# Where two small tables lie during a sort, and when the attention's weights and keys are fetched

### What is the reference?

```python
edge_index = jnp.stack([src, dst])
# L0: 4 layers; m = silu(silu([h[row],h[col]] @ w1 + b1) @ w2 + b2), summed by row, then a node MLP
x = _layernorm(x + _L0_gnn_ref(x, edge_index, ...), axis=-1)
# L1: attention; q = x @ Wq; k, v from x[dst], edge_attr_9, the weights Cqk, Cv and an MLP of edge_attr_64
x = _layernorm(x + _L1_gnn_ref(x, edge_attr_64, edge_attr_9, ..., edge_index), axis=-1)
# L2: messages silu(silu([x[src],x[dst],edge_attr_16] @ W1 + b1) @ W2 + b2), summed by dst, node MLP
x = _layernorm(x + _L2_gnn_ref(x, edge_index, edge_attr_16, ...), axis=-1)
# L3: normalised graph convolution
x = _layernorm(x + _L3_gnn_ref(x, edge_index), axis=-1)
```

### What does the change do?

The iota row and the triangular mask of the sort are kept in bank 2 of PSUM (the mask's tile in SBUF is gone; the iota in SBUF is kept, and copied once). The weights of the attention are now loaded by the scalar engine's queue (the largest) and the sync engine's ahead of the output product of L0, and so are its keys; the node rows that need the layer norm are stored between the layer norm and the transposition. The same bytes are moved by the same number of DMAs.

```diff
-        earlier = ts("earlier", [P, P])
+        iota_ps, earlier = bank[2][:, 0:P], bank[2][:, P:2 * P]
...
-            dve.tensor_tensor(oh_hi[j][:], node_iota[:, 0:NB].unsqueeze(1).broadcast_to([P, W, NB]),
+            dve.tensor_tensor(oh_hi[j][:], iota_ps[:, 0:NB].unsqueeze(1).broadcast_to([P, W, NB]),
                               hi8[:, bass.ds(i * W, W)].unsqueeze(2).broadcast_to([P, W, NB]), ALU.is_equal)
-            dve.tensor_tensor(oh_lo[j][:], node_iota[:].unsqueeze(1).broadcast_to([P, W, P]),
+            dve.tensor_tensor(oh_lo[j][:], iota_ps.unsqueeze(1).broadcast_to([P, W, P]),
                               lo8[:, bass.ds(i * W, W)].unsqueeze(2).broadcast_to([P, W, P]), ALU.is_equal).then_inc(digits.sem, 1)
...
-            dve.tensor_scalar(earlier[:], node_iota[:], lane[:, 0:1], None, ALU.is_lt)
+            dve.tensor_copy(iota_ps, node_iota[:])
+            dve.tensor_scalar(earlier, node_iota[:], lane[:, 0:1], None, ALU.is_lt)
...
-                        ins = dve.scalar_tensor_tensor(tied[:, t, :], node_bc[j][:, t * P:(t + 1) * P], nodec[:, t:t + 1], earlier[:],
+                        ins = dve.scalar_tensor_tensor(tied[:, t, :], node_bc[j][:, t * P:(t + 1) * P], nodec[:, t:t + 1], earlier,
                                                        ALU.is_equal, ALU.mult, accum_out=ties[j][:, t:t + 1])
```

```diff
         net.close()
+        deg = sb("deg", [P, NB])
...
+        def weights1_act():
+            act.dma_start(wq[:], L1_Wq).then_inc(loaded.sem, 16)
+            for half, C in enumerate((L1_Cqk, L1_Cv)):
+                o = slice(half * 128, (half + 1) * 128)
+                for s in range(S):
+                    act.dma_start(cw[(s % 2) * D:(s % 2 + 1) * D, s // 2, o], C[:, s, :]).then_inc(loaded.sem, 16)
+            loaded.n += 16 * (1 + 2 * S)
+        def weights1_sp():
+            loaded.at(sp.dma_start(wo1[:], L1_W_out), 16)
+            loaded.at(sp.dma_start(wself[:], L1_W_self), 16)
+            loaded.at(sp.dma_start(gamma[:], rows(L1_gamma)), 16)
+            loaded.at(sp.dma_start(beta[:], rows(L1_beta)), 16)
+            sp.wait_ge(done.sem, done.n)
+            sp.nop(nofuse=True)
+            loaded.at(sp.dma_start(nodeT[0:1].rearrange("(a b) -> a b", a=1), no_node[:]), 16)
+        def x_rows_sp():
+            for k in range(2):
+                loaded.at(sp.dma_start(xr2[:, k * D:(k + 1) * D].rearrange("(b p) f -> p b f", p=P), xn[:]), 16)
+        step(dve.memset(no_node[:], -2.0))
+        weights1_act()
+        weights1_sp()
+        keyt_d = kr[0]
+        keys_pe("d", done.n)
+        keys_dve("d", keyt_d)
+        keys_sp("d", keyt_d)
         summed_up = sig("x_added")
...
         layernorm(xn)
-        deg = sb("deg", [P, NB])
+        x_rows_sp()
         transpose_nodes(xn, xT)
...
-        keyt_d = kr[0]
-        keys_pe("d", done.n)
-        keys_dve("d", keyt_d)
-        keys_sp("d", keyt_d)
-        step(dve.memset(no_node[:], -2.0))
-        weights1_sp()
+        sp.wait_ge(loaded.sem, loaded.n)
+        sp.wait_ge(features_out.sem, features_out.n)
+        sp.nop(nofuse=True)
         join()
```

More of the change, by code:

```diff
@@ L1386, in build, with t1 @@
         net.close()
+        deg = sb("deg", [P, NB])
+        ctx1 = ctx.enter_context(ExitStack())
+        def t1(name, shape, dt=F32):
+            return ctx1.enter_context(nc.sbuf_tensor(name, shape, dt))
+        wq = t1("wq", [D, H * HD])
+        cw = t1("cw", [P, KC, OKV])
+        wo1 = t1("wo1", [P, D])
+        wself = t1("wself", [D, D])
+        gamma = t1("gamma", [P, D])
+        beta = t1("beta", [P, D])
+        qtab = hT
+        attall = t1("attall", [P, TILES["d"] * H])
+        no_node = t1("no_node", [1, 1])
+        xcc = ptab[0:D, 0:CHN]
+        def weights1_act():
[23 more added lines that the diff above has]
+        keys_sp("d", keyt_d)
         summed_up = sig("x_added")
```

### What did one profiled run look like?

How to read it: one execution, slowest core, us unless ns; L and a number is a source line. 1 busy time by engine, 2 the same in 40 slices (tenths; PEclk the granted TensorE clock), 3 DMA queues, 4 the chain that set the end, 5 groups by cost and what they waited for, 6 DMA issues and landing times. The chain is left out here.

```text
span 17022.3 us, 184073 instructions
## 1 busy us (share of the span) xinstructions
PE 9571.5 (56%) x46241; PEld 7545.6 (44%) x46242; DVE 5815.2 (34%) x14092; ACT 1424.6 (8%) x2535; POOL 8520.6 (50%) x8276
## 2 busy tenths in 40 slices
PE   2004611487555555655555667888998455666232
PEld 1004500244454454544445555666666354555222
DVE  7004600000333233323323333444444762333222
ACT  0000000233000000100010000000000000000000
POOL 5662177300665465455646654555555004554666
PEclk6555555788666666667666768999999566777555
DMA  1002311233111111111111114666666221111111
GB/s 45 12 13 72 100 43 29 69 117 109 39 39 39 45 39 38 33 51 38 39 35 39 40 36 127 174 172 175 173 174 168 67 67 39 43 43 35 24 22 22
DMA packets 818892, 1141.33 MB, mean 67 GB/s; under 512 B 245287, under 2 KB 442295, under 8 KB 817333
## 3 DMA queue, kind: packets, MB, share of 16 engines
q1 hardware_dynamic: 368706, 611.18, 12.4%
q0 software_dynamic: 277888, 340.47, 8.8%
q10 hardware_dynamic: 172146, 187.95, 3.3%
HBM read 939.74 MB, written 199.09 MB: 67 GB/s over the span
## 5 line engine op out<-in xcount | busy, mean ns | idle before, releaser
L1085 POOL DMA_INDIRECT gx_l<-xr,gi_l x4160 | 4269.6, 1026 | 5217.1 <-DVE gi_l L1169 4012.3
L1191 DVE TENSOR_TENSOR aggT_l<-aggT_l,psum 64x128 f32 x4160 | 1160.6, 279 | 3775.6 <-issue 1553.6
L1565 PE MATMUL psum<-cw,xa 128*128 128x256 f32 (+1 forms) x8320 | 2203.9, 408 | 35.0 <-issue 31.6
L1565 PEld LDWEIGHTS psum<-cw,xa 128*128 128x128 f32 (+1 forms) x8320 | 1501.5, 196 | 681.3 <-issue 533.8
L1553 POOL DMA_INDIRECT wkv<-wtab,ei x832 | 869.8, 1045 | 911.8 <-issue 582.8
L1242 PE MATMUL psum<-ptab,oht 128*128 x6656 | 1029.4, 309 | 522.3 <-issue 465.2
L718 POOL DMA_INDIRECT slots_d<-rows_d,row_d x806 | 821.2, 1019 | 931.9 <-DVE rows_d L731 644.1
L1242 PEld LDWEIGHTS psum<-ptab,oht 128*128 128x128 f32 x6656 | 972.4, 226 | 577.2 <-issue 576.5
L705 POOL DMA_INDIRECT slots_s<-rec_s,row_s x806 | 933.3, 1158 | 489.2 <-issue 485.8
L1123 PE MATMUL psum<-b,onesb 3*128 3x512 bf16 x520 | 261.8, 504 | 1591.7 <-ACT h_l L1148 1267.1
L2123 POOL DMA_INDIRECT gx_l<-xr,gi_l x832 | 830.9, 999 | 499.4 <-issue 255.0
(11 more groups left out here) (340 smaller groups left out, 12534.3 us busy)
## 6 DMA issues: line engine op xcount, KB each, us to landing
shb<-shT SPq DMA_DIRECT2D x1872, 128.0 KB
kr<-keyrow_s SPq DMA_DIRECT2D x416, 256.0 KB
gx_l<-xr,gi_l POOLq DMA_INDIRECT x4992
wtab<-eo ACTq DMA_DIRECT2D x152, 512.0 KB
vtab<-kv ACTq DMA_DIRECT2D x208, 256.0 KB
v_in<-vtab SPq DMA_DIRECT2D x104, 512.0 KB, 3.3
hT<-noderow SPq DMA_DIRECT2D x101, 512.0 KB
kr<-keyrow_d SPq DMA_DIRECT2D x208, 128.0 KB
```

Source lines behind the costliest of these rows:

```text
L1085: pool.indirect_dma_start(gx[j][:, c_, :], None, xr, bass.IndirectOffsetOnAxis(ap=gi[j][:, c_:c_ + 1], axis=0)).then_inc(rows_in[j].sem, 16)
L1191: ins = dve.tensor_tensor(a, a, sums(j, h), ALU.add)
L1565: ins = pe.matmul(bank[2 + p][:, t % 2 * OKV:(t % 2 + 1) * OKV], xa[j][0:n_, c, t * P:(t + 1) * P], cw[0:n_, c, :], start=c == 0, stop=c = ...
```

### How long did it take before?

| | before |
|---|---|
| median of 3 runs | 17027.61 us |
| the profiled execution | 17024.08 us |
| its span | 17022.3 us |
| TensorE (PE) busy | 9571.5 us, 56% |
| VectorE (DVE) busy | 5815.2 us, 34% |
| GpSimd (POOL) busy | 8520.6 us, 50% |
| ScalarE (ACT) busy | 1424.6 us, 8% |
| mean granted TensorE clock | 0.694 |

### What happened to the run time?

Change in run time: +0.14%.

The change made the kernel a little slower. Against the kernel before on the same chip, 42 runs each, the time went from 17026.27 us to 17046.46 us (medians), a ratio of 1.0014 with a 95% interval of 1.0008 to 1.0021. The profiled execution after took 17045.38 us.

What follows compares the result with a forecast made beforehand. The prediction took GpSimd's scatters, which slow the placing loop, to be what matters in the sort; 186 us there plus 25 us at the attention gave 17027.6 - 211 = 16817, say 16820 us, range 16770 to 17020.

Steps and rivals of the forecast that it cites:

- VectorE's operations keep their length with a PSUM operand: In the sort: a VectorE operation on 320 elements takes 0.49 us with a PSUM operand or with two SBUF operands.
- GpSimd's standstill of 143 us is VectorE's doing and goes away: Counting loop: VectorE's two-SBUF-input operations block GpSimd's scatter for 143.41 us; with the iota in PSUM it is let through.
- The scatters would end at 1215 us: First scatters: 806 at 1.28 us from 157 us end at 1189, taken as 1215 us, 209 us earlier.
- The counting loop would stay at 1.4 us a turn: Counting loop of the sort: unstated assumption that its turns keep their speed beside the freed scatters.
- the strongest way to slower: Counting loop falls to 67 us a turn until scatters end near 1240 us; sort ends near 2110, time 17070 us.
- A microsecond of slow placing turns is replaced by 7.3/67 of one: Placing loop: turns go from 67 to 7.3 us once scatters end, so the sort ends 209 x 0.89 = 186 us earlier.
- All of the sort's end carries through: After the sort: second scatter and edge MLP start from its end, so all of the 186 us is kept.
- The early fetch gives 25 us: Attention: 29.7 us of keys, weights and stores go behind other work, less 1 us barrier and about 4 us for keys.
- a GpSimd that stays blocked: Sort: GpSimd is not let through, only the attention's 25 us remain, and the time is 17003 us.
- the slowed counting loop: Sort: counting falls to 67 us a turn beside the scatters; with the 25 us regained the time is 17070 us.

### Why was the prediction wrong?

The forecast was 16820 us with a range of 16770 to 17020, against 17026.27 before; measured were 17046.46 us. The sort by destination has two loops of 101 turns: the counting loop with 8 matmuls a turn, then the placing loop with 26.

The main cause of the outcome is this: while GpSimd issues its scatters back to back, TensorE's signals reach the other engines at about 2.8 us per matmul, and the change took away the one thing that had spared the counting loop from that. With the sort's two tables in PSUM and nothing else changed, the kernel took 16825.29 us against 16799.78 us (ratio 1.0023, 1.0009 to 1.0038); with GpSimd made to pause between its scatters, and all else as in the kernel after, it took 15773.34 us (ratio 0.9385, 0.9370 to 0.9399).

- *VectorE's operations keep their length with a PSUM operand.* Right: 1.21 to 1.22 us for 1024 elements either way, and the placing loop takes 7.2 to 7.3 us a turn with either kind of table.
- *GpSimd's standstill of 143 us is VectorE's doing and goes away.* Right for this loop: the longest scatter went from 143.41 us to 1.18 us, and the last one started at 1277.9 us instead of 1423.5 us. The Trainium skill, page "SBUF — State Buffer", section "Who interferes with whom", has the rule: a VectorE instruction with two SBUF inputs contends with a GpSimd instruction that reads SBUF, one with at most one does not (outside the 2-port modes). The traces agree: 143.41 us in the kernel before, 143.3 us with the tables back in SBUF and only the early fetch kept, at most 1.18 us in the three kernels with the iota in PSUM and scatters back to back beside the counting. The standstill is no necessity of the operands, however: with iota back in SBUF for the counting loop alone, and the rest as in the kernel after, no scatter took over 3.06 us and the two engines alternated.
- *The scatters would end at 1215 us.* Mis-sized: the last began at 1277.9 us. They followed at 1.28 us in most places, but with stretches at 1.38 to 1.40 us and longer gaps between, 1.40 us on average.
- *The counting loop would stay at 1.4 us a turn.* This is the step that failed. It was not written as a term of the sum but taken for granted; it appeared only as the strongest way to slower, and that came out in kind (counting slowed until the scatters end, the sort's end moved later). Its time of 17070 us was near by a cancellation: it put a counting turn at 67 us instead of 22.4 and the scatters' end at 1240 us instead of 1278, so it had 86 counting turns left instead of 48, 53 us too much, and the scatters' end 38 us too early. I had discounted it on the ground that the loop issues no DMA of its own. That was no ground: the delay is in TensorE's signals. A counting turn has 8 matmuls and took 22.4 us; with every matmul done twice it took 44.8 us; a placing turn of 26 took 72.8 us in the kernel before, and a turn of the edge MLP with 16 took 44.8 us beside the second scatters of both kernels. All four are 2.8 us per matmul; as each matmul has its own weight load, 1.4 us per TensorE instruction fits as well. Two placing turns of the kernel before:

```profile
427.16 0.37 DVE L620 TENSOR_TENSOR chosen<-psum,oh_hi 128x200 f32<-128x200 f32 x1 [66.66 <-issue]
499.99 0.37 DVE L620 TENSOR_TENSOR chosen<-psum,oh_hi 128x200 f32<-128x200 f32 x1 [67.30 <-remote]
572.87 0.37 DVE L620 TENSOR_TENSOR chosen<-psum,oh_hi 128x200 f32<-128x200 f32 x1 [67.45 <-remote]
```

- *A microsecond of slow placing turns is replaced by 7.3/67 of one.* Right by itself, but with counting slowed the exchange is another. In the kernel before, counting was over in 143 us, and the 1088 us from the first tie operation of the placing loop (335.3 us) to the last scatter held some 16 placing turns, worth 16 x 7.3 = 117 us later on. In the kernel after, the 1100 us from the start of counting to the last scatter held some 50 counting turns, worth 50 x 1.4 = 70 us. So after the last scatter the kernel before had 2041 - 1424 = 617 us of sort left, the kernel after 2091 - 1278 = 813 us. The scatters ended 146 us earlier and 196 us more was left: 50 us lost.
- *All of the sort's end carries through.* Right: +50.5 us there, +50.4 us at the start of the second scatters, +55 us at the first products of L0.
- *The early fetch gives 25 us.* Right in the trace, 26 us. With it alone the kernel took 16756.85 us against 16762.23 us, ratio 0.9994 (0.9981 to 1.0007), which neither shows nor denies it.

Sum of what happened: +55 - 26 = +29 us against the measured 20 us (14 to 36 us by the interval). Between the two traces the four layers of L0 also differ by -26 us and all that follows the first copy of the query product by +18 us. The sum leaves both out: runs of one and the same kernel spread over 95 us and more here, and nothing ties these two to the change.

The time stayed within 0.3% of that before, which had been given 0.29. Two of the cases named beforehand lie there, a GpSimd that stays blocked (17003 us) and the slowed counting loop (17070 us); it was the second.

The gain was there to be had. With the counting loop's iota in SBUF and the placing loop's tables in PSUM the kernel took 16633.51 us (ratio 0.9929, 0.9914 to 0.9944): GpSimd advanced at the pace of the counting turns, 1.41 us a scatter, and TensorE's signals came in time.

What stays open: by what path scatters hold up TensorE, whether its matmuls end late or only their signals, and what in the pace decides. Every run here is one whose span and granted clock were recorded; whether the recording has a part in the delay wasn't tried. The average pace alone doesn't decide: in 100 us of counting the kernel after ran 66 scatters and 5 slow turns, the kernel with the counting loop's iota in SBUF 67 scatters and 66 turns. Both stretches, in that order (length, then busy us (xinstructions) of TensorE, its weight loads, VectorE, ScalarE and GpSimd, clock, DMA share, GB/s; a turn has 8 matmuls):

```profile
350.00:450.00 100.00, 1.88 (x40) 1.50 (x40) 7.49 (x10) 0.00 (x0) 63.42 (x66) 0.50 0.02 1
230.00:330.00 100.00, 24.66 (x528) 19.63 (x528) 95.23 (x133) 0.00 (x0) 79.78 (x67) 0.50 0.02 1
```

In the first, GpSimd issued runs of scatters 1.28 us apart and between them was itself held to 1.40 us and more; in the second, VectorE held it to 1.41 us. That would fit something shared that drains one scatter per 1.40 us and stays full once GpSimd outruns it, but no run separates this from other paths. A pause in the second scatters wasn't tried. That holding the scatters back until after the sort gave nothing (ratio 0.9996, 0.9983 to 1.0010) fits: the edge MLP then met them instead.

### What carries over to other kernels?

Before an engine is set free from a block, ask what its freedom will do to the loop that blocked it: here the block of 143 us shielded a loop that then fell from 1.4 to 22.4 us a turn. A turn that is long for no visible reason is best divided by what each engine did in it; here "2.8 us per matmul" in three different loops points at TensorE's side of the hand-over, and the rows of before held it already: 338 matmuls in 875 us of slow placing turns are 2.6 us each. Where GpSimd scatters many small rows beside a loop in which TensorE hands results on, try spacing the scatters out: first scatters that ended 401 us later than in the kernel before (1824.8 against 1423.5 us) went with a kernel 1026 us shorter.

### What did the runs show of the hardware that was not expected?

- Beside back-to-back scatters of 128 rows of 8 bytes (first scatters) or 116 bytes (second scatters), TensorE's signals to VectorE and ScalarE come at 2.8 us per matmul with its weight load, in order and with a backlog (43 us after the start of the matmuls in the trace), while those of VectorE to TensorE arrive within 0.2 us. A small write and a wait for it, 0.73 us more per scatter, removed this for the first scatters: counting turns took 1.4 us and placing turns 7.3 to 7.5 us beside them.
- The same VectorE operations can hold a scatter up for 143.41 us, or alternate with the scatters one for one. Where they alternated, VectorE's queue had a wait of 0.95 us for TensorE within its first turns; that such a gap decides it is a guess, and wasn't tried.
- The kernel before took 17026, 16762 and 16800 us in the three sets of runs, the last two of them on different chips (1.6% from highest to lowest), with a granted clock of 0.69 to 0.70 in all of them; times of different sets aren't comparable at the size of this change.
